# One-hots of the lower digits made edge by edge, in a sort ahead of a graph attention layer

### Which function is being tuned?

```python
q, k, v = split(layernorm(x) @ Wqkv + bqkv)
s, t = edge_index                      # 50000 edges, 3125 nodes
qe = q[s] * SCALE + edge_attr @ Wq_rpe + bq_rpe
ke = k[t] + edge_attr @ Wk_rpe + bk_rpe
compat = einsum('ehd,ehd->eh', qe, ke)
attn = segment_softmax(compat, s)
x = x + segment_sum(v[t] * attn, s)
x = x + moe_ffn(layernorm(x))          # 8 experts, 2 of them for each node
```

### Which lines change?

The one-hots of the second pass are made by eight operations instead of one. Each compares a row 0..127 (`lo_seq`, a new tile) with one number per partition (`b_f`), so it reads one tensor in SBUF; before, one operation read `lo_no` and the broadcast columns of `lo_b`. The tile `loB` now has the edge column outside and the 128 digits inside. The first pass keeps its single operation with its order of elements, through a view of the same tile.

```diff
-        loB = [sb(f"loB{n}", [EP, P, TB], BF16) for n in range(2)]
+        loB = [sb(f"loB{n}", [EP, TB, P], BF16) for n in range(2)]
         lo_no = sb("lo_no", [EP, P, TB], BF16)
+        lo_seq = sb("lo_seq", [EP, P], BF16)
...
+        def lo_inner(k):
+            return loB[k][:, :, :].rearrange("p j n -> p (j n)").rearrange("p (n j) -> p n j", j=TB)
...
+            nc.gpsimd.iota(lo_seq[:, :], [[1, P]], base=0, channel_multiplier=0,
+                           allow_small_or_imprecise_dtypes=True).then_inc(S["lo_ready"], 1)
...
-            def onehot(i, k):
+            def onehots_inner(i, k):
                 first = i * TB
                 cols = lo_b[:, first:first + TB] if isinstance(i, int) else lo_b[:, bass.ds(first, TB)]
-                return V.tensor_tensor(loB[k][:, :, :], lo_no[:, :, :],
+                return V.tensor_tensor(lo_inner(k), lo_no[:, :, :],
                                        cols.unsqueeze(1).to_broadcast([EP, P, TB]), ALU.is_equal)
...
             def lo_onehot(i, k):
                 ge(dve, S["loB_used"], i - 1)
-                onehot(i, k).then_inc(S["loB_ready"], 1)
+                for j in range(TB):
+                    ins = V.tensor_scalar(loB[k][:, j, :], lo_seq[:, :], b_f[:, bass.ds(i * TB + j, 1)], None, ALU.is_equal)
+                ins.then_inc(S["loB_ready"], 1)
...
-                    mm = T.matmul(bank[7][:, 0:NB], loB[k][:, :, j],
+                    mm = T.matmul(bank[7][:, 0:NB], lo_inner(k)[:, :, j],
...
-                    T.matmul(bank[k][:, j * NB:(j + 1) * NB], loB[k][:, :, j],
+                    T.matmul(bank[k][:, j * NB:(j + 1) * NB], loB[k][:, j, :],
...
-                    mm = T.transpose(bank[2][:, :].bitcast(BF16)[:, j * P:j * P + EP], loB[k][:, :, j], identb[0:EP, 0:EP])
+                    mm = T.transpose(bank[2][:, :].bitcast(BF16)[:, j * P:j * P + EP], loB[k][:, j, :], identb[0:EP, 0:EP])
```

More of the change, by code:

```diff
@@ L705, in _ @@
                 V.tensor_scalar(hiA[:, a, :], hi_b, float(a), None, ALU.is_equal).then_inc(S["a_ready"], 1)
-            dve.wait_ge(S["lo_ready"], 2)
-            def onehot(i, k):
+            dve.wait_ge(S["lo_ready"], 3)
+            def onehots_inner(i, k):
                 first = i * TB
                 cols = lo_b[:, first:first + TB] if isinstance(i, int) else lo_b[:, bass.ds(first, TB)]
-                return V.tensor_tensor(loB[k][:, :, :], lo_no[:, :, :],
+                return V.tensor_tensor(lo_inner(k), lo_no[:, :, :],
                                        cols.unsqueeze(1).to_broadcast([EP, P, TB]), ALU.is_equal)
@@ L716, in pass1 @@
                 ge(dve, S["hist"], i - 1)
-                onehot(i, k).then_inc(S["onehot"], 1)
+                onehots_inner(i, k).then_inc(S["onehot"], 1)
             batches(dve, pass1)
```

### Where does the old version spend its time?

How to read it: one execution, slowest core, us unless ns; L and a number is a source line. 1 busy time by engine, 2 the same in 40 slices (tenths; PEclk the granted TensorE clock), 3 DMA queues, 4 the chain that set the end, 5 groups by cost and what they waited for, 6 DMA issues and landing times.

```text
span 1683.7 us, 36706 instructions
## 1 busy us (share of the span) xinstructions
PE 1331.0 (79%) x8040; PEld 1015.8 (60%) x8041; DVE 1058.4 (63%) x3637; ACT 682.1 (41%) x2296; POOL 1025.3 (61%) x1032
## 2 busy tenths in 40 slices
PE   5838787877777756999999999999992436999996
PEld 5736666665666534677777777777771433666664
DVE  6566666666666654677687777777773652555553
ACT  4413222222222215566566666666650542222221
POOL 1057777777777777777777777777760472333332
PEclk9966655566666657999999999999996557999999
DMA  8931111111111117889988888888864432333332
GB/s 245 391 117 45 39 38 35 39 39 35 39 39 39 38 46 220 272 277 281 279 261 255 254 256 253 254 256 254 252 205 137 154 119 73 52 54 55 54 54 28
DMA packets 188961, 245.46 MB, mean 146 GB/s; under 512 B 66620, under 2 KB 155564, under 8 KB 188520
## 3 DMA queue, kind: packets, MB, share of 16 engines
q0 software_dynamic: 55024, 138.30, 29.6%
q1 hardware_dynamic: 133880, 106.60, 20.7%
HBM read 171.11 MB, written 74.72 MB: 146 GB/s over the span
## 4 chain that ended last, share of the span: by engine, by line
PE 36%; POOL 20%; issue 13%; DMA 13%; DVE 9%; SPq 5%; ACT 2%; DVEq 0%; POOLq 0%; ACTq 0%
POOL sorted_edges L607 12%; DMA kv<-kv_table,rec 7%; PE bank L1596 7%; POOL kv L622 7%; PE bank L1689 7%; PE bank L1705 6%; PE bank L1574 3%; PE bank L1571 3%; DMA sorted_edges<-recb,pos 3%; PE bank L1568 3%; SPq L432 3%; DVE same L801 2%; PE bank L1697 1%; PE bank L1555 1%; POOL routed_rows L652 1%
## 5 line engine op out<-in xcount | busy, mean ns | idle before, releaser
L622 POOL DMA_INDIRECT kv<-kv_table,rec x492 | 470.2, 956 | 155.6 <-issue 131.1
L607 POOL DMA_INDIRECT sorted_edges<-recb,pos x392 | 401.7, 1025 | 217.4 <-issue 115.6
L1596 PE MATMUL bank<-wv,ohw 128*128 128x272 f32 x984 | 249.6, 397 | 1.0 <-ACT sums L1338 1.0
L669 POOL DMA_INDIRECT out_x<-yt,dest x57 | 89.0, 1561 | 191.9 <-DVE yt L1197 137.5
L1596 PEld LDWEIGHTS bank<-wv,ohw 128*128 128x128 f32 x984 | 180.3, 193 | 34.1 <-issue 1.5
L948 DVE TENSOR_TENSOR wv<-kv,bank 128x1024 f32<-128x1024 f32 x123 | 148.8, 1210 | 0.3 <-ACT bank L1329 0.3
L1508 PEld LDWEIGHTS bank<-cnt,loBT 128*128 128x128 f32 x784 | 129.2, 258 | 9.8 <-issue 9.5
L1508 PE MATMUL bank<-cnt,loBT 128*128 128x25 f32 x784 | 133.2, 326 | 1.1 <-issue 0.9
L1568 PE MATMUL bank<-Wrpe,eaT 116*128 116x256 bf16 x492 | 97.1, 279 | 43.2 <-DMA kv<-kv_table,rec 36.9
L1689 PE MATMUL bank<-W1s,xtT 128*128 x228 | 115.7, 631 | 15.9 <-issue 9.1
L1571 PE MATMUL bank<-qw,ohT 128*128 128x256 bf16 x738 | 124.6, 278 | 0.0
(11 more groups left out here) (264 smaller groups left out, 2793.6 us busy)
## 6 DMA issues: line engine op xcount, KB each, us to landing
sorted_edges<-padrec SPq DMA_DIRECT2D x41, 360.0 KB
rec<-sorted_edges SPq DMA_DIRECT2D x123, 120.0 KB
node_sums<-sums SPq DMA_DIRECT2D x123, 119.0 KB
qw<-q_table SPq DMA_DIRECT2D x123, 96.0 KB
kv<-kv_table,rec POOLq DMA_INDIRECT x492
xt<-routed_rows SPq DMA_DIRECT2D x57, 130.0 KB, 2.1
sorted_edges<-recb,pos POOLq DMA_INDIRECT x392
W1s<-in_L_ffn_W SPq DMA_DIRECT2D x2, 2048.0 KB, 16.0
```

The costliest lines, as they stand in the source:

```text
L607: nc.gpsimd.indirect_dma_start(rec_dram, bass.IndirectOffsetOnAxis(pos[k][:, j:j + 1], 0), recb[k][:, j, :], None).then_inc(S[f"scat{k}"], 16)
L622: nc.gpsimd.indirect_dma_start(kv[k][:, j, :], None, kv_dram, bass.IndirectOffsetOnAxis(rec[k][:, j, F_T:F_T + 1].bitcast(I32), 0)).then_i ...
L1596: mm = T.matmul(bank[2][:, 0:AW], oh32[k][:, :], wv[k % 2][:, j, :, :].rearrange("p h d -> p (h d)"), start=(j == 0), stop=(j == G - 1))
```

### How long did it take before?

| what | value |
|---|---|
| time, median of 3 | 1688.1 us (1687.31 to 1688.42) |
| time of the profiled execution | 1685.55 us |
| span of the profiled execution | 1683.7 us |
| PE busy | 1331.0 us (79%) |
| DVE (VectorE) busy | 1058.4 us (63%) |
| POOL (GpSimd) busy | 1025.3 us (61%) |
| ACT (ScalarE) busy | 682.1 us (41%) |
| POOL, L607, scatters of the sort, x392 | 401.7 us busy, mean 1025 ns |
| DVE, L711, one-hots in the second pass, each | 0.68 us |

### What happened to the run time?

The edit hardly moved the run time (-0.16%).

| | median | range | runs |
|---|---|---|---|
| before | 1687.82 us | 1684.71 to 1692.16 | 19 |
| after | 1684.85 us | 1682.9 to 1689.21 | 19 |

The ratio after to before is 0.9984, 95% interval 0.9977 to 0.9991. The change is a gain of about 3 us where 13 were forecast. The profiled execution has a span of 1682.3 us, 1.4 us under that of before.

The account below looks back on a forecast made before the run. The prediction took GpSimd's scatters to bound the sort's second pass. Stretch removed, 17 us, minus 4 us for the first batches gave 13 us less: 1675 us, range 1669 to 1688.

Parts of the forecast that it names:

- The bound of the stage: Sort's second pass, 89 to 629 us: GpSimd's scatters bound it, eight taking 10.2 us plus delays, almost no wait for VectorE.
- What the one-hots cost: Second pass: one scatter a batch, started during the two-input one-hot, takes 0.37 us more; gone from about 46 batches, 17 us.
- That nothing takes its place: Second pass: the 17 us of removed stretch counted in full, with only 4 us set against it, 13 us less.
- VectorE's price: Eight small operations ahead of the positions add 0.9 to 1.6 us a batch on VectorE; over 3 us are spare.
- The first batches: Start of the second pass: only these batches wait for positions, paying 1 to 1.5 us each, 3 to 4 us together.
- The other side: Second pass: the eight shut GpSimd out, several scatters stretch, positions come late; 0.3 us more a batch, 1702 us; slower 0.09.
- TensorE: Its loads of the one-hots, now contiguous, are off the path; no gain or cost counted.

### Why was the prediction wrong?

**The bound of the stage: right.** The prediction took the sort's second pass to be bound by GpSimd, whose scatters follow one another with 0.30 us between two. After the change the whole idle time of GpSimd from 180 to 600 us (100.9 us before 317 scatters) is gaps of 0.30 us, but for three of 1.75, and none is a wait for VectorE.

**What the one-hots cost: right.** The forecast was that 0.37 us would vanish from about 46 batches, 17 us. In the trace of before 44 scatters start within the one-hot operation and are stretched by 15.9 us together; after the change 45 start within the small operations, and only one is stretched, by 0.07 us. That one input leaves a start alone was read from a single row, though, a scatter that began 0.06 us into such an operation, and as a rule it doesn't hold: in the same trace another operation with one tensor in SBUF (the layer norm's `xl`), begun 0.15 us ahead of a scatter, stretched it by 0.13 us (it took 1.10 us). So this step came out partly by luck: each small operation was short, 0.25 us.

**That nothing takes its place: wrong, and this is the step that failed.** The sum counted the stretch of one operation as gone and took every other scatter to stay at 0.97 us. But a scatter that starts within any VectorE operation that reads two tensors in SBUF can be held by it, and the loop has more such operations. The main cause of the small outcome: 12.4 of the 15.9 us came back at three subtractions, the third part of the edge attributes with the third part of queries and keys behind it (7.76 us in 22 scatters, held to the end of the second) and the second part of queries and keys (4.66 us in 21). In the kernel before, none of these stretched a scatter. With the three made multiplications of one tensor by a zero per partition, which leaves those parts out, the changed kernel took 1671.0 us against 1685.45 of before, while the same edit in the kernel before brought nothing (1685.5 us).

**Why they were missed before and met after.** VectorE starts a batch when the scatters of the batch before the last have landed: in both kernels the batch's first operation comes, in nearly every batch, 3.4 us after the last of those scatters started (3.65 where that one was itself held by 0.24). So its operations stand at fixed places among the scatter starts, which come every 1.27 us. Before, the scatter that the one-hots stretched (start at 397.26 us) covered the third parts (397.67 and 398.06), and the second part (392.33) came 0.17 us behind a start. The change took out that 0.37 us and made VectorE's one-hots 0.7 us longer (1.39 us for 0.68), which put a start into the third part (397.84 in 397.68 to 397.98) and another 0.06 us behind the beginning of the second part (392.50 after 392.44). That it is phase, and no property of those three, is shown by two more small operations ahead of the eight: VectorE did 0.32 us more a batch, and the kernel took 1671.8 us against 1684.14.

**What holds a start.** A second tensor in SBUF does: starts 0.05 to 0.06 us into the second part of queries and keys were held by 0.24 us as long as it subtracted two tensors, and not at all once it multiplied one. With the one-hots as a single two-tensor operation of 1.22 us, edge by edge in memory, a scatter of 0.97 us took 1.88 and the kernel 1711.15 us. It is not the only thing that does: 4 of 22 starts at the third parts were held by about 0.29 us when these read one tensor too. How much of the 7.76 us there lay in the second input, and how much in an operation that ran 0.02 us longer, stays open; the price was that of these operations either way. The Trainium skill, "SBUF — State Buffer", section "Who interferes with whom", says that a VectorE instruction with two SBUF inputs contends with a GpSimd instruction that reads SBUF, because its second input comes through the read interface the two share, and that whoever comes first keeps it. The traces agree on both halves: the scatter reads its positions from SBUF and, starting 0.17 us into a two-input operation of 1.22 us, takes 1.88 us; started 0.17 us ahead of one of 0.42 us, it takes 0.97. Once in the changed kernel a scatter started only 0.04 us into the second part of queries and keys; it took 0.97 us, and VectorE's operation 0.50 us instead of 0.42. By that rule the question was never which operation goes but which two-input operation the next start meets, and the prediction didn't ask it.

**VectorE's price: too high, without effect.** 0.9 to 1.6 us more a batch were forecast; it is 0.71 (1.39 for 0.68), since eight in a row follow each other every 0.16 us, though each one's record lasts 0.25. The positions never made GpSimd wait in the steady part, as forecast. The first batches were to pay 3 to 4 us; the first scatter started 1.4 us later, and 0.7 us of this was made good in the two waits that follow (8.85 and 5.65 us before, 7.63 and 6.17 after), so they cost 0.7 us.

**The other side.** The way named for slower, that small operations shut GpSimd out, did not come: of the 45 starts within them one was held, by 0.07 us.

**TensorE: right.** Its weight loads of the one-hots fell from 144 to 102 ns with the columns contiguous, and nothing waited for them on the path that bounds the stage.

### What carries over to other kernels?

When an engine's short regular starts are held by another engine's operations, list every operation of the kind that holds them and where each lies in the period; taking the one away that is met now gains only what the next one in line doesn't take back. Where two engines are locked in step, a delay of a few tenths of a microsecond can be worth as much as removing the work: here 0.32 us more work a batch in front of those operations took the changed kernel from 0.9984 to 0.993 of the time before, some 9 us more (0.0054 x 1685). So test such a change together with a small shift, or with all operations of its kind, before judging it.

### What did the runs show of the hardware?

- A scatter held by a VectorE operation with two SBUF tensors ends about as much later as that operation's record still has to run, less 0.13 us. Median remaining time against median stretch: 0.37 and 0.24 us (128x256 subtraction), 0.50 and 0.37 (one-hots of before), 1.03 and 0.90 (the single broadcast operation), 3.08 and 2.95 (`before_it`).
- Operations with one input in SBUF and one in PSUM don't hold it. In the kernel before, 22 scatters start within L806 (`picked`) with about 0.40 us of it still to run; in the kernel after, 44 start within the same operation (L814) and 51 within L809 (`same`). None is stretched by over 0.02 us.
- Length alone doesn't hold it either: the reductions of `before_it` (L850 before, one tensor in SBUF) last 3.36 us, and the four scatters that start in them, with 0.97 to 2.25 us still to run, take 0.97 us.
- One input and a number per partition can hold it too, in some cases. In the kernel before, L751 (`xl`) began 0.15 us ahead of a scatter and stretched it by 0.13 us; in the run with the three subtractions replaced, L770 did so twice, begun 0.14 and 0.20 us ahead (by 0.08 and 0.03 us), where 19 starts 0.04 to 0.06 us into it were free. At the third parts the starts that were held had 0.138 us or more of the first operation still to run. What decides between an earlier and a later beginning, nothing here shows.
- Who is there first is decided within a few hundredths of a microsecond: a start 0.05 us into the second part of queries and keys was held by 0.24 us, one 0.04 us into it was not.

Rows for the last two points, the first two from the kernel before, the others from the kernel after:

```profile
287.62 0.40 DVE L751 TENSOR_SCALAR xl<-xs,negmean,rstd 128x256 f32 x1
287.77 1.10 POOL L607 DMA_INDIRECT sorted_edges<-recb,pos  x1 [0.30 <-issue]
...
329.68 0.50 DVE L770 TENSOR_TENSOR qkres<-qk,qkp 128x256 f32<-128x256 f32 x1
329.72 0.97 POOL L613 DMA_INDIRECT sorted_edges<-recb,pos  x1 [0.30 <-issue]
...
350.44 0.42 DVE L770 TENSOR_TENSOR qkres<-qk,qkp 128x256 f32<-128x256 f32 x1
350.49 1.21 POOL L613 DMA_INDIRECT sorted_edges<-recb,pos  x1 [0.30 <-issue]
```

- In each trace three gaps between scatters last 1.75 us instead of 0.30, behind the 113th, the 225th and the 337th scatter whatever the kernel, so every 112 scatters (before they begin at 257.5, 406.2 and 555.2 us). No VectorE operation explains them, and nothing here shows their cause.
